# One decoder layer on one core: the gate half of W1 and six x_int transposed by DMA, the residual taken from x itself, LN3 scalars in four rounds, context means in eight pieces, new orders

**Profiler page.** The page is one execution under the profiler, slowest core; times in us unless marked ns, Lnnn a source line. Parts: engine busy times, 40 slices in busy tenths (PEclk is TensorE's granted clock), DMA queues, the critical chain, the costliest instruction groups (busy, mean ns, idle before and its releaser), DMA issues.

```text
span 94.5 us, 2287 instructions
## 1 busy us (share of the span) xinstructions
PE 82.9 (88%) x730; PEld 62.7 (66%) x730; DVE 73.1 (77%) x206; ACT 62.8 (66%) x169; POOL 74.3 (79%) x150
## 2 busy tenths in 40 slices
PE   5999599699999998999999999969879999796650
PEld 3798386498768675677866787856757776573320
DVE  5055967996997759877987967798899789999541
ACT  0514214797896778697768788487977878567710
POOL 5358688999989999887667686989569899899740
PEclk9999999999999999999999999999999999999997
DMA  2999999990800002990000000000003442373241
GB/s 37 342 317 404 419 404 412 380 303 21 166 7 0 0 5 46 230 106 0 0 7 0 0 0 0 0 7 3 0 13 70 83 83 55 77 169 117 68 166 56
DMA packets 12660, 10.81 MB, mean 114 GB/s; under 512 B 8346, under 2 KB 11368, under 8 KB 12520
## 3 DMA queue, kind: packets, MB, share of 16 engines
q1 hardware_dynamic: 12410, 10.43, 38.1%
q10 hardware_dynamic: 238, 0.23, 0.9%
HBM read 7.64 MB, written 1.06 MB: 92 GB/s over the span
## 4 chain that ended last, share of the span: by engine, by line
PE 42%; POOL 33%; issue 11%; DVE 5%; ACT 4%; POOLq 2%; DVEq 0%; ACTq 0%
POOL gate_up L1202 7%; PE ps_r L310 6%; PE ps_s L468 5%; PE ps_r L337 4%; POOL ctx_aug L1208 4%; POOL ffn L1233 4%; POOL y_out L1241 3%; PE ps_q L351 3%; PE ps_y L407 3%; PE ps_x L423 3%; POOL rot_c L1160 2%; POOL qk_rot L1188 2%; PE ps_s L387 2%; PE ps_s L375 2%; PE ps_y L399 2%
## 5 line engine op out<-in xcount | busy, mean ns | idle before, releaser
L1202 POOL TENSOR_TENSOR gate_up<-gate,out_rows 128x704 f32<-128x704 f32 x7 | 12.0, 1717 | 2.6 <-ACT gate L756 1.9
L310 PE MATMUL ps_r<-warm 128*128 128x256 bf16 x61 | 9.3, 309 | 1.1 <-DVE warm L810 1.1
L897 DVE RECIPROCAL y_rsum<-ps_y 128x128 f32<-128x128 f32 x8 | 7.6, 952 | 1.2 <-PE ps_y L402 1.1
L310 PEld LDWEIGHTS ps_r<-warm 128*128 128x128 bf16 x61 | 6.7, 112 | 2.7 <-DVE warm L810 1.1
L468 PE MATMUL ps_s<-gate_hi,x_int_T 128*128 128x352 f32 x28 | 7.5, 347 | 0.9 <-ACT gate L756 0.8
L468 PE MATMUL ps_s<-up_int,x_int_T 128*128 128x352 f32 x32 | 7.1, 344 | 0.6 <-DVE hid L1034 0.6
L558 PE MATMUL ps_y<-w_T,h_T 128*128 128x256 bf16 (+1 forms) x42 | 6.5, 275 | 1.1 <-ACT ffn L744 0.6
L770 ACT ACTIVATE h_int<-hid,h_inv 128x704 int16<-128x704 f32 x7 | 6.2, 883 | 1.6 <-DVE h_inv L1048 1.6
L468 PE MATMUL ps_s<-gate_lo,x_int_T 128*128 128x352 f32 x28 | 6.8, 323 | 0.0
L892 DVE TENSOR_REDUCE qk_rot<-ps_s 128x4 f32<-128x512 f32 x8 | 5.5, 683 | 1.4 <-PE ps_s L375 1.2
L1039 DVE TENSOR_REDUCE h_amax<-hid 128x1 f32<-128x704 f32 x7 | 6.1, 876 | 0.1
(11 more groups left out here) (184 smaller groups left out, 269.4 us busy)
## 6 DMA issues: line engine op xcount, KB each, us to landing
ctxT<-in_ctxT SPq DMA_DIRECT2D x1, 1024.0 KB, 9.1
w_raw<-in_w SPq DMA_DIRECT2D x2, 512.0 KB, 11.5
ctx_aug<-in_ctx SPq DMA_DIRECT2D x1, 1024.0 KB, 16.5
out_x<-y_out SPq DMA_DIRECT2D x8, 128.0 KB, 1.7
x_aug<-in_x SPq DMA_DIRECT2D x1, 768.0 KB, 7.3
xT<-in_xT SPq DMA_DIRECT2D x1, 768.0 KB, 10.3
w_raw<-in_w SPq DMA_DIRECT2D x1, 704.0 KB, 14.3
out_rows<-scale_rows_dram SPq DMA_DIRECT2D x1, 480.0 KB, 4.0
```

The lines of the kernel that those rows point to most:

```text
L310: nc.tensor.matmul(ps_r[:, 0:2 * T], warm[:, 0:P], warm[:, :], start=True, stop=True)
L897: nc.vector.reciprocal(y_rsum[j % 3][:, :], ps_ys).then_inc(s["y_rsum_done"], 1)
L1202: nc.gpsimd.tensor_tensor(gate_up[j % 2][:, :, :], gate[j % 2][:, :, :], up_row.rearrange("p (i f) -> p i f", i=2), ALU.mult).then_inc(s[" ...
```

**Old kernel.**

| | us |
|---|---|
| median of two runs | 97.08 |
| the profiled execution's own time | 96.34 |
| its span in the profile | 94.5 |
| busy: PE, DVE, ACT, POOL | 82.9, 73.1, 62.8, 74.3 |
| chain that ended last, share of the span | PE 42%, POOL 33%, issue 11%, DVE 5%, ACT 4% |
| DMA transposes, issue to landing: one hidden batch, one half of W2, the up half of W1 | 2.7, 5.4, 3.8 |
| load of the broadcast scale rows, issue to landing | 4.0 |
| VectorE, 128 x 704 product out of PSUM (line 1034) | 0.951 |

**Reference program.**

```python
x = x + attn(layernorm(x))                 # x: 8 x 128 x 256
x = x + xattn(layernorm(x), ctx_2048, mask)
x = x + ffn(layernorm(x))

def _quant_dequant(v, axis):
    scale = jnp.maximum(jnp.max(jnp.abs(v), axis=axis, keepdims=True) / 127.0, 1e-8)
    return jnp.clip(jnp.round(v / scale), -127.0, 127.0) * scale

def ffn(x):                                # w_gate_up: 1408 x 256, w_down: 256 x 704
    xq = _ste(x, axis=-1)
    w1q = _ste(w_gate_up, axis=-1)
    gate_up = jnp.einsum('bsh,oh->bso', xq, w1q)
    gate, up = (gate_up[..., :704], gate_up[..., 704:])
    hq = _ste(jax.nn.silu(gate) * up, axis=-1)
    return jnp.einsum('bsi,oi->bso', hq, _ste(w_down, axis=-1))
```

**Patch.** The gate half of W1 goes, like the up half, through a DMA transpose as int16. VectorE then multiplies it by a scale row that a new load broadcasts to all partitions (two pieces, one for each half of the features), ScalarE copies the high part, VectorE subtracts. The rescaling on POOL and the transposes on TensorE go. x_int of batches 0 to 5 is transposed by a DMA each; ScalarE copies from SBUF in place of PSUM. POOL no longer centres x: the residual adds x and minus the mean in one VectorE instruction (the extra column holds twice the mean). The scalars of the third layer norm are taken for batches 0 to 3, 4 and 5, 6, and 7. The context means are spread between other TensorE steps. Buffers that are free at the time are reused for the transposed data, and the lists of all five engines are reordered.

```diff
-    def centre_x(j):
-        pool.wait_ge(s["ln1_negmean_ready"], min(j, 2) + 1)
-        nc.gpsimd.tensor_scalar(x_aug[:, j, 0:D], x_token(j), ln1_negmean[:, j:j + 1], 1.0, ALU.add, ALU.mult)...
+    (rstd_1)  nc.gpsimd.tensor_scalar(x_mean(first, n), x_mean(first, n), 2.0, 1.0, ALU.mult, ALU.mult).then_inc(s["mean_doubled"], 1)
     def residual_1(j):
         done(dve, "attn_done", j)
-        done(dve, "x_centred", j)
-        nc.vector.tensor_tensor(x1c[:, j, :], ps_y[:, 0:DA], x_aug[:, j, 0:DA], ALU.add)...
+        dve.wait_ge(s["mean_doubled"], min(j, 2) + 1)
+        nc.vector.scalar_tensor_tensor(x1c[:, j, :], ps_y[:, 0:DA], ln1_negmean[:, j:j + 1], x_token(j, 0, DA), ALU.add, ALU.add)...
-    def rescale_gate(p): ...      # POOL: w1_q = w1_int * w1_scale, two tiles
-    def transpose_gate(p, last, k): ...   # PE: four transposes into ps_r
+    def transpose_gate():         # SP
+        done(sp, "w1_int_ready", 2)
+        sp.dma_start_transpose(w1_T[:, 0:GT + 1, :, :]..., w1_int[:, 0:GT + 1, :]...).then_inc(s["gate_T_loaded"], 16)
+    def load_rows():              # SP
+        sp.wait_ge(s["scale_rows_stored"], 16)
+        sp.dma_start(gate_row, scale_rows_dram...[0:FF]...to_broadcast([P, FF])).then_inc(s["gate_row_loaded"], 16)
+        sp.dma_start(out_rows[:, :], ...).then_inc(s["rows_loaded"], 16)
+    def scale_gate(c):            # DVE
+        dve.wait_ge(s["gate_T_loaded"], 16)
+        dve.wait_ge(s["gate_row_loaded"], 16)
+        nc.vector.tensor_tensor(gate_T[c][:, 0:GT * P]..., w1_T[:, 0:GT, c, :], gate_row[:, 0:GT * P]..., ALU.mult)
+        nc.vector.tensor_tensor(gate_T[c][:, GT * P:FF], w1_T[:, GT, c, 0:FL], gate_row[:, GT * P:FF], ALU.mult)...
+    def upper_gate(c):            # ACT
+        nc.scalar.copy(gate_hi[:, c, :], gate_T[c])...
+    def lower_gate(c):            # DVE
+        nc.vector.tensor_tensor(gate_lo[:, c, :], gate_T[c], gate_hi[:, c, :].bitcast(F32), ALU.subtract)...
+    def transpose_x(j):           # SP, j = 0 to 5
+        done(sp, "x_int_ready", j)
+        sp.dma_start_transpose(x_T[:, j, :, :], x_int[:, j, :]).then_inc(s[f"x_T_{j}_loaded"], 16)
-    def scale_x(j): ...           # POOL: columns of one batch
+    def scale_x(first, n, count):
+        pool.wait_ge(s["x2_sumsq_done"], n)
+        nc.gpsimd.tensor_scalar(ln3_var[:, first:n], x2_sumsq[:, first:n], 1.0 / D, LN_EPS, ALU.mult, ALU.add)...
+        nc.gpsimd.tensor_tensor(r3[:, first:n], ln3_var[:, first:n], pow_exp[:, first:n], ALU.pow)...
+        pool.wait_ge(s["x_step_done"], n)
+        nc.gpsimd.tensor_tensor(x_scale[:, first:n], x_step[:, first:n], r3[:, first:n], ALU.mult)...
...
+    (SP)   transpose_gate(); transpose_up(); store_rows(); transpose_w2(0); load_rows(); transpose_w2(1)
+           transpose_x(0); ...; transpose_x(5); transpose_h(0); ...
+    (PE)   scores(0); project(1); keep_warm(5); mean_ctx_first(None, 0)
+           transpose_q_max(0); mean_ctx(1); score_keys(0); mean_ctx(2); transpose_qk(1); mean_ctx(3)
+           mask_scores(1); mean_ctx(4); project(2); scores(1); weigh_values(0); mean_ctx(5); transpose_q_max(1)
+           mean_ctx(6); transpose_qk(2); score_keys(1); project_out(0); project(3); mask_scores(2)
+           transpose_x1(0); mean_ctx(7); ...
+    (DVE)  bias_cross(2); scale_gate(0); residual_1(3); rotate(6); scale_gate(1); max_scores(5) ...
+           lower_gate(0); rotate(7); residual_1(4); amax_x(2); max_scores(6); ... lower_gate(1); max_cross(4) ...
+    (POOL) ... whole_x2(2); rstd_2(5); scale_x(0, 4, 1); drop_later_keys(7); whole_x2(3); whole_x2(4); rstd_2(6)
+           widen_gate(0); whole_x2(5); rstd_2(7); scale_x(4, 6, 2); widen_gate(1); ...
```

More of the change, by code:

```diff
@@ L50, in decoder_layer @@
     CM = 61
+    X_BY_DMA = 6
     BY_DMA = 6
@@ L147, in decoder_layer @@
         x_int_T = sb("x_int_T", [P, B, DC, T], F32R)
-        gate = [sb(f"gate{i}", [P, 2, FH]) for i in range(2)]
+        gates = sb("gates", [P, 2, 2, FH])
         gate_up = [sb(f"gate_up{i}", [P, 2, FH]) for i in range(2)]
@@ L167, in decoder_layer @@
         w1_flat = w1_raw[:, :, :].rearrange("p o d -> p (o d)")
-        UT = (WT - GT) * DC * P // 2
-        up_T = w1_flat[:, 0:UT].bitcast(I16).rearrange("p (o c t) -> p o c t", c=DC, t=P)
-        padded = w1_flat[:, UT:UT + 2 * FC * P].bitcast(BF16).rearrange("p (i f) -> p i f", f=FC * P)
+        w1_T = w1_flat[:, 0:WT * DC * P // 2].bitcast(I16).rearrange("p (o c t) -> p o c t", c=DC, t=P)
+        gate = [gates[:, i] for i in range(2)]
+        gate_T = [gates[:, c].rearrange("p i f -> p (i f)") for c in range(DC)]
+        gate_row = hid[1][:, :, :].rearrange("p i f -> p (i f)")
         w2_bf = padded[:, 0:DC]
         h_bf = [padded[:, DC + i] for i in range(2)]
+        x_T = w2_raw[:, :, :].rearrange("p c f -> p (c f)")[:, 0:X_BY_DMA * D // 2].bitcast(I16).rearrange("p (j c t) -> p j c t", c=DC, t=T)
         w1_scale = w_scale[:, 0:WT]
@@ L177, in decoder_layer, with x_token, x_mean, x_var @@
         scale_rows_dram = nc.dram_tensor("scale_rows_dram", [WT + DC, P], F32).ap()
-        def x_token(j):
-            return x_second[:, 0:D] if j == 1 else x_aug[:, j, 0:D]
+        def x_token(j, first=0, n=D):
+            return x_second[:, first:n] if j == 1 else x_aug[:, j, first:n]
+        def x_mean(first, n):
+            return x_second[:, D:DA] if first == 1 else x_aug[:, first:n, D]
+        def x_var(first, n):
+            return x_second[:, DA:DA + 1] if first == 1 else x_aug[:, first:n, DA]
         def x_feature(j, c):
@@ L264, in _ @@
-            sp.dma_start(out_rows[:, :], scale_rows_dram.rearrange("o p -> (o p)")[FF:2 * FF + D].unsqueeze(0).to_broadcast([P, FF + D])).then_inc(s["rows_loaded"], 16)
-            done(sp, "pads_zero", 0)
-            for c in range(DC):
+            def transpose_gate():
+                done(sp, "w1_int_ready", 2)
+                sp.dma_start_transpose(w1_T[:, 0:GT + 1, :, :].rearrange("p o c t -> p (o c) t"),
+                                       w1_int[:, 0:GT + 1, :].rearrange("p o d -> p (o d)")).then_inc(s["gate_T_loaded"], 16)
@@ new lines, in transpose_up, with store_rows @@
+            def transpose_up():
+                done(sp, "w1_int_ready", 4)
+                sp.dma_start_transpose(w1_T[:, GT + 1:WT, :, :].rearrange("p o c t -> p (o c) t"),
+                                       w1_int[:, GT + 1:WT, :].rearrange("p o d -> p (o d)")).then_inc(s["up_T_loaded"], 16)
+            def store_rows():
+                done(sp, "scale_rows_ready", 0)
+                sp.dma_start(scale_rows_dram, scale_rows[:, :]).then_inc(s["scale_rows_stored"], 16)
+            def load_rows():
+                sp.wait_ge(s["scale_rows_stored"], 16)
+                sp.dma_start(gate_row, scale_rows_dram.rearrange("o p -> (o p)")[0:FF].unsqueeze(0).to_broadcast([P, FF])).then_inc(s["gate_row_loaded"], 16)
+                sp.dma_start(out_rows[:, :], scale_rows_dram.rearrange("o p -> (o p)")[FF:2 * FF + D].unsqueeze(0).to_broadcast([P, FF + D])).then_inc(s["rows_loaded"], 16)
@@ L267, in _, with transpose_w2 @@
+            def transpose_w2(c):
+                sp.wait_ge(s["const_set"], SET["pads"])
                 done(sp, "w2_bf_ready", c)
                 sp.dma_start_transpose(w2_T[:, :, c * P:(c + 1) * P], w2_bf[:, c, :]).then_inc(s[f"w2_T_{c}_loaded"], 16)
+            def transpose_x(j):
+                if j == 0:
+                    done(sp, "w2_int_ready", DC - 1)
+                done(sp, "x_int_ready", j)
+                sp.dma_start_transpose(x_T[:, j, :, :], x_int[:, j, :]).then_inc(s[f"x_T_{j}_loaded"], 16)
@@ L283, in store_out @@
                 sp.dma_start(out[j], y_out[:, j, :]).then_inc(s["out_stored"], 16)
+            transpose_gate()
+            transpose_up()
+            store_rows()
+            transpose_w2(0)
+            load_rows()
+            transpose_w2(1)
+            transpose_x(0)
+            transpose_x(1)
+            transpose_x(2)
+            transpose_x(3)
+            transpose_x(4)
+            transpose_x(5)
             transpose_h(0)
@@ L326, in bias_wo, with mean_ctx_first, mean_ctx @@
                 nc.tensor.matmul(ps_y[:, 0:D], wo_raw[:, D:D + P], wo_raw[:, 0:D], start=True, stop=True).then_inc(s["wo_biased"], 1)
-            def mean_ctx(last, k):
+            def mean_ctx_first(last, k):
                 bank_r_free(pe, last, k)
                 done(pe, "any_diag_ready", 0)
[L332 to L338, removed]
+                nc.tensor.matmul(ps_r[:, 0:B * CM].rearrange("p (b n) -> p b n", n=CM)[:, :, 0], mean_w[0:B, :], any_diag[:, :],
+                                 start=True, stop=True)
+                mean_ctx(0)
+            def mean_ctx(j):
+                if j == 0:
+                    pe.wait_ge(s["ctxT_loaded"], 16)
+                for c in range(DC):
+                    last = nc.tensor.matmul(ps_r[:, j * CM + 1:(j + 1) * CM], ctxT[:, j, c, :], mean_w[:, 1:CM],
```

(140 more changed lines are left out.)

212 lines of the change are left out of this document (49 added, 163 removed).

**After the run.** The edit saved 2.6% of the run time.

The changed kernel takes 94.63 us (median of 11, 93.52 to 95.3), the kernel before 97.66 us beside it. The ratio is 0.9735 with a 95% interval of 0.9678 to 0.9791, so 2.65% or 2.6 us less. The medians, 3.0 us apart, also count slow executions (four of the ten of before, at 99.65 to 100.5 us), which the ratio leaves out. The profiled execution of the changed kernel took 95.35 us.

What follows compares the result with a forecast made beforehand. The prediction took the chain of waits through POOL, about 25 to 38 us, and TensorE's context-means block just ahead as the bound. Sum: 97.1 - 3 - 1 = 93.1 us, 90.2 to 96.4 in 8 of 10 cases.

Steps and rivals of the forecast that it cites:

- The first 3 us: Up to 38 us, mainly POOL's stretch from about 25 us: 6.7 us removed from POOL, of which 3 us were taken as gain.
- the slack of VectorE and ScalarE: About 25 to 38 us and just ahead: with POOL off the chain, these engines limit next, leaving 3.2 us in 20 us.
- The last 1 us: Behind 38 us: 1 us gained from POOL's halved LN3 scalars, freeing it for the gates from 55 us, and the x_int transposes.
- has 3 us left: From 38 to 55 us: TensorE is full and VectorE has 3 us free, while VectorE gains work.
- the 1.5 to 2 us estimated: VectorE's added work: four 704-wide instructions of up to 0.95 us replace six 256-wide ones, 1.5 to 2 us more.
- The end: Feed-forward end, some 30 us bound by gates, products and stores: keeps its work and only starts earlier.
- The way to the other side: VectorE stops for the scale row, or x_int transposes hold the first gate products: 2 to 3 us lost, giving 98 us.

**Why the prediction was right in direction and 1.5 us too fast.**

The kernel went from 97.66 to 94.63 us, a gain of 2.6 us by the ratio of 0.9735; forecast were 93.1 us and a gain of 4 us, 3 of them up to 38 us and 1 behind. The main cause of the gain: ahead of TensorE's transposes between the third and the fourth batch, three things ended within a microsecond of each other. They are TensorE's block of context means (till 22.5 us), POOL's rotated sum of the third batch, late behind centrings and rescalings (till 22.1 us), and VectorE's score maximum of the second batch, late behind maxima of W1 (till 21.5 us). The change cut up the first, relieved the second and moved the third forward, and the fourth batch's rotation came 3.4 us earlier, counted from the centring of the first weights.

- **The first 3 us: right size by luck, wrong weight and place.** The prediction took the 6.7 us removed from POOL as the source and cut them to the slack of VectorE and ScalarE, mostly between 25 and 38 us. POOL's relief by itself shows no gain: the kernel before with only that measured 1.0013 times the kernel before, because TensorE's block still ended at 22.5 us. With the block put back into the changed kernel it took 96.62 us, 2.0 us more. With POOL's work put back instead it took 99.09 us, 4.0% more, part of which is a lower granted clock. So the block and POOL's work both had to go. The gain lies ahead of the fourth rotation, at 25.4 us before, and not in the stretch behind it, which the prediction named first. The prediction also named the block in its first sentence and then gave it no term.
- **The two alone are not all of it.** With the means in pieces and POOL relieved, but the old lists, the kernel before gained 1.4 us (ratio 0.9852), and only 0.7 us at the fourth rotation: there TensorE went on at 21.73 us, behind VectorE's score maximum. The rest, some 1.2 us by the ratios, goes with the new lists and the gate transposes taken off TensorE. The chains point to VectorE's order, with the score maximum ahead of the last maximum of W1, but neither was run apart.
- **The last 1 us didn't come.** The step that failed was that VectorE "has 3 us left" from 38 to 55 us and that its added work would therefore cost nothing, while freed POOL time and missing x_int transposes would gain. VectorE's work for the gate grew from 2.1 us in six instructions to 4.6 us in six others, so the 1.5 to 2 us estimated were 2.5 us. And the 2.1 us had been done between 25.8 and 32.7 us, so that all 4.6 us came new to the stretch from 38 us on; VectorE is busy for 15.99 of 17 us there (13.93 before). From the fourth rotation to the eighth exponential the kernel takes 29.1 us, 28.7 us before. With the four scaling instructions (2.8 us) left out it took 93.32 us, 1.9 us less by the ratios and 1.3 us by the medians: what the forecast expected there is about what VectorE took. That VectorE was idle for 18% of that stretch did not make the added work free.
- **The end kept its length**, as forecast: from the eighth exponential to the end of the span 40.4 us before and after. POOL's powers fell from 4.4 to 2.8 us and nothing followed: POOL's idle time ahead of its gate products grew from 2.6 to 4.7 us, most of it spent waiting for ScalarE.
- **The way to the other side did not happen.** It had VectorE stopped until the scale row came back, or the x_int transposes holding the first gate products. The scale row was issued at 31.0 us and landed 3.7 us later, 3.3 us before VectorE's first scaling at 38.0 us; the x_int transposes landed in 2.3 to 2.9 us.

**What to carry to other kernels.**

When two or three engines end side by side ahead of the same step, taking work off one can measure as nothing; look, in the timeline of each, for what else ends within a microsecond, and remove, spread or move all of it. A long block on an in-order engine that isn't urgent is best cut into pieces between urgent steps. Before work moves to an engine that is four fifths busy, price it as if all of it lay on the chain, and check there whether it really does.

**What the runs showed of the hardware.**

A late start of TensorE cost more than its own length. With POOL's work put back into the changed kernel, TensorE was busy for 1.55 and then 0.72 of 2 us, with single waits of 0.62 and 1.40 us, and its granted clock then stood at 0.50 from 22 to 28 us. Of the 4.2 us by which the fourth rotation came later, 2.5 us were the later start and 1.7 us the slow products. The Trainium skill, "TensorE: Matmul & The Clock Gate", section "A second HAM failure mode: psum-queue depth-cycling", tells of a kernel whose short idles between groups of products made the clock alternate between its two levels. This trace agrees in that short waits went ahead of the lower level; it shows one fall and one return, no alternation.

The same thirty warm-up products took from 4.79 to 6.25 us in the profiled executions, and what hangs on them shifts with them. The loads, which start with the program, do not, so counting from the centring is good to some 0.3 us only. Up to 1.5 us of the difference between two traces can come from the warm-up:

```profile
1.11 5.03 PE ps_r L310 x30
```

```profile
1.10 6.25 PE ps_r L355 x30
```

The first line is of the chain of the kernel before, the second of the changed kernel. In the first, 5 or 6 products fall into each microsecond up to 4 us and 12 into the one from 5 us on; in the second it is 5 to 7 up to 7 us, almost to their end. The granted clock reads 1.00 in both stretches, so the record doesn't show the cause. The same page of the Trainium skill, section "Part 1: The HAM clock gate (the 'warmup' mystery)", says that the number of slow products at the start varies from run to run. These lines agree that it varies, here between two kernels; that the clock is behind it is not shown.
